# Between two LoRA layers and an attention loop: weight pieces, first keys, key norm, rope products and a gather in another order on four engines

**Profiler page.** How to read it: one execution, slowest core, us unless ns; L and a number is a source line. 1 busy time by engine, 2 the same in 40 slices (tenths; PEclk the granted TensorE clock), 3 DMA queues, 4 the chain that set the end, 5 groups by cost and what they waited for, 6 DMA issues and landing times.

```text
span 1226.2 us, 28250 instructions
## 1 busy us (share of the span) xinstructions
PE 1206.2 (98%) x7132; PEld 1053.3 (86%) x7132; DVE 892.2 (73%) x2228; ACT 749.4 (61%) x2012; POOL 730.1 (60%) x901
## 2 busy tenths in 40 slices
PE   8997999999999999999999999999999999999998
PEld 6876888888888888888888888888888888888887
DVE  5654877777777777777777777777777777777753
ACT  3524666666676666676666676666676666676631
POOL 4784656656666656666666666666666666663521
PEclk9999999999999999999999999999999999999999
DMA  6677755445554445554455454445555555553101
GB/s 209 227 283 237 212 166 144 139 150 167 153 165 140 143 149 167 152 167 137 143 153 167 152 163 139 146 152 166 153 157 143 142 156 162 157 154 74 40 17 52
DMA packets 235709, 186.77 MB, mean 152 GB/s; under 512 B 142362, under 2 KB 185122, under 8 KB 235682
## 3 DMA queue, kind: packets, MB, share of 16 engines
q1 hardware_dynamic: 225026, 148.68, 42.3%
q0 software_dynamic: 10080, 36.70, 8.7%
q10 hardware_dynamic: 576, 1.05, 0.2%
HBM read 143.39 MB, written 43.00 MB: 152 GB/s over the span
## 4 chain that ended last, share of the span: by engine, by line
PE 89%; POOL 3%; DMA 2%; SPq 2%; DVE 1%; issue 1%; ACT 0%; ACTq 0%; POOLq 0%; DVEq 0%
PE SP L78 12%; PE SP L79 12%; PE SP L80 12%; PE PP L1508 11%; PE MB L78 7%; PE MB L80 7%; PE MB L79 7%; PE MA L78 6%; PE MA L80 6%; PE MA L79 6%; PE SP L1470 2%; DMA chunk<-in_kv_chunks,chunk_rows 1%; POOL WL L162 1%; PE MB L1478 1%; DMA Wraw<-in_W 0%
## 5 line engine op out<-in xcount | busy, mean ns | idle before, releaser
L842 ACT ACTIVATE PH<-PP 128x512 fp32r<-128x512 f32 x320 | 190.3, 596 | 239.7 <-PE MA L80 173.8
L603 POOL TENSOR_SCALAR S<-S,rinv 128x640 f32<-128x640 f32 x256 | 204.5, 799 | 199.0 <-DVE rinv L1129 198.2
L1114 DVE CUSTOM_DVE_ANT_0 S<-SP,mask 128x640 f32<-128x640 f32 x256 | 209.7, 819 | 74.2 <-PE SP L80 66.4
L1133 DVE TENSOR_TENSOR PL<-PP,PH 128x512 fp32r<-128x512 f32 x320 | 218.8, 684 | 41.0 <-ACT PH L842 40.9
L831 ACT ACTIVATE S<-S,nbias,rstd 128x640 f32<-128x640 f32 x256 | 234.7, 917 | 9.5 <-DVE nbias L1123 9.4
L1508 PEld LDWEIGHTS PP<-ident,S 128*128 128x128 f32 x1280 | 155.7, 141 | 35.2 <-DVE PL L1133 0.8
L1508 PE MATMUL PP<-ident,S 128*128 128x128 f32 x1280 | 181.3, 272 | 0.6 <-DVE PL L1133 0.6
L78 PE MATMUL SP<-KTP,QTP 128*128 128x320 f32 x512 | 169.9, 332 | 1.0 <-DVE QTP L1100 0.6
L79 PE MATMUL SP<-KTP,QTP 128*128 128x320 f32 x512 | 158.4, 309 | 0.0
L80 PE MATMUL SP<-KTP,QTP 128*128 128x320 f32 x512 | 158.0, 309 | 0.0
L78 PE MATMUL MA<-PH,VH 128*128 128x512 f32 x320 | 141.7, 443 | 0.4 <-DVE PL L1133 0.3
(11 more groups left out here) (212 smaller groups left out, 2924.6 us busy)
## 6 DMA issues: line engine op xcount, KB each, us to landing
X<-x_parts SPq DMA_DIRECT2D x64, 512.0 KB, 4.2
Wraw<-in_W SPq DMA_DIRECT2D x63, 320.0 KB, 3.3
kT_pages<-chunk SPq DMA_DIRECT2D x66, 256.0 KB, 2.5
v_pages<-chunk SPq DMA_DIRECT2D x66, 256.0 KB, 2.8
KR<-kT_pages SPq DMA_DIRECT2D x64, 256.0 KB, 5.3
VR<-v_pages SPq DMA_DIRECT2D x64, 256.0 KB, 2.9
mask<-mask_rows SPq DMA_DIRECT2D x64, 128.0 KB, 3.2
x_parts<-KTP SPq DMA_DIRECT2D x12, 256.0 KB, 3.0
```

What stands on the lines that cost most here:

```text
L603: pool.tensor_scalar(S[:, j.half, h, :], S[:, j.half, h, :], rinv[:, j.half, h:h + 1], 1.0, ALU.mult, ALU.mult).then_inc(probs, 1)
L842: act.activation(P_parts(t)[0], pT_banks[t % 2], ACT.Copy).then_inc(p_high, 1)
L1114: dve.tensor_tensor_reduce(out=halves(S[:, j.half, h, :]), in0=halves(score_bank)[:, :, 0:NK // 2], in1=halves(mask[:, j.half, :]), scale=1.0,
L1133: dve.tensor_tensor(P_parts(t)[1], pT_banks[t % 2], f32(P_parts(t)[0]), ALU.subtract).then_inc(p_split, 1)
```

**Old kernel.**

| what | value |
|---|---|
| time, median of 3 runs | 1226.5 us (1225.52 to 1227.15) |
| the profiled execution's own time | 1227.87 us |
| its span | 1226.2 us |
| granted TensorE clock, mean | 0.998 |
| TensorE (PE) busy | 1206.2 us, 98% |
| VectorE (DVE) busy | 892.2 us, 73% |
| ScalarE (ACT) busy | 749.4 us, 61% |
| GpSimd (POOL) busy | 730.1 us, 60% |

**Task.**

```python
x = x + L0(x)   # x W^T + 2 * sum over 2 experts of gate * (x A_e^T) B_e
x = x + L1(x)   # x W^T + 0.5 * (x A[labeler]) B^T
x = x + L2(x)   # attention: 32 query heads, 8 key heads, D = 128
x = x + L3(x)   # x W^T + b + 2 * (x A[adapter]) B[adapter]

# L2, for each batch and key head
q = rope(rmsnorm(x Wq^T));  k = rope(rmsnorm(x Wk^T));  v = x Wv^T
k_all = concat([k_cache[block_table], k])      # 512 cached + 128 new keys
v_all = concat([v_cache[block_table], v])
scores = q @ k_all.T / sqrt(128);  masked where a cached key is past the length
o = softmax(scores) @ v_all;  out = o Wo^T
```

**Change tried.** It moves calls within the lists of SyncE, GpSimd, ScalarE and VectorE; TensorE's list stays as it is, and no operation is added or taken out. `load_piece(NPIECE)` is the load of the ninth piece, `AHEAD` is the tenth, `LEAD` is chunk 10.

```diff
--- before.py
+++ after.py
@@ -492,9 +492,6 @@
                     if k == 4:
                         sp.wait_ge(mask_made, 1)
                         sp.dma_start(mask_rows, mask[0:B, 0, 0:L]).then_inc(mask_stored, 16)
-                    if k == 5:
-                        sp.wait_ge(first_split, NPIECE - ON_DVE)
-                        load_piece(NPIECE)
                     for s in range(2 * k - 2, 2 * k):
                         if 0 < k < 5:
                             store_chunk(Step(0, s))
@@ -509,17 +506,18 @@
                         load_x(Step(0, k - 3))
                     if k == 4:
                         load_kT(Step(0, 0))
-                        load_kT(Step(0, 1))
-                        load_v(Step(0, 0))
+                        sp.wait_ge(first_split, NPIECE - ON_DVE)
+                        load_piece(NPIECE)
                         sp.wait_ge(mask_stored, 16)
                         load_mask(Step(0, 0))
+                        load_v(Step(0, 0))
+                        load_kT(Step(0, 1))
                         load_mask(Step(0, 1))
                         store_chunk(Step(0, NCH))
+                sp.wait_ge(w_split, 1)
+                load_piece(AHEAD)
                 load_x(Step(0, 2))
                 store_chunk(Step(0, NCH + 1))
-                sp.wait_ge(w_split, 1)
-                load_piece(AHEAD)
-                store_chunk(Step(0, LEAD))
                 store_x(B - 2)
                 load_v(Step(0, 1))
                 load_kT(Step(0, 2))
@@ -527,6 +525,7 @@
                 load_piece(AHEAD + 1)
                 load_x(Step(0, 3))
                 store_x(B - 1)
+                store_chunk(Step(0, LEAD))
                 load_mask(Step(0, 2))

             beginning()
@@ -754,13 +753,13 @@
                 k_rope_sums(Step(0, 0))
                 q_rope_sums(Step(0, 0))
                 norms(Step(0, 0))
+                split_piece(NPIECE, 1)
                 gather_chunk(Step(0, NCH + 1))
-                split_piece(NPIECE, 1)
-                gather_chunk(Step(0, LEAD))
                 split_piece(AHEAD, 2)
                 k_rope_sums(Step(0, 1))
                 q_rope_sums(Step(0, 1))
                 norms(Step(0, 1))
+                gather_chunk(Step(0, LEAD))
                 for h in range(REP):
                     normalise(Step(0, 0), h)

@@ -991,6 +990,7 @@
                 if k + 2 < B:
                     high_x(k + 2)
                 if k == 7:
+                    kv(Step(0, 0))
                     q_squares(Step(0, 0))
                 if k + 1 < B:
                     second_weight(k + 1)
@@ -1005,20 +1005,17 @@
                 if k == 0:
                     for i in range(KC + 1, 2 * KC + 1):
                         high_part(i)
-                elif k == 7:
-                    kT(Step(0, 0))
                 elif k in (2, 3):
                     for i in range(3):
                         high_first_piece(3 * k - 6 + i)
                 elif k in (4, 6):
                     high_first_piece(6 if k == 4 else 7)
-                if k == 6:
-                    kv(Step(0, 0))
                 if k == 7:
                     qT(Step(0, 0))
-                    knT(Step(0, 0))
+                    kT(Step(0, 0))
                     act.wait_ge(base_done, B)
                     w_high_part(NPIECE, 1)
+                    knT(Step(0, 0))

             def beginning():
                 act.dma_start(x_raw[0], v["xT"][:, 0, :, :].rearrange("p c t -> p (c t)")).then_inc(xT_in[0], 16)
@@ -1040,11 +1037,11 @@
                 high_x1(B - 1)
                 exp(first, 0)
                 high_low(B - 1)
+                w_high_part(AHEAD, 2)
                 exp(first, 1)
                 act.wait_ge(x_stored, 32 * (B - 2))
                 kT(second)
                 high_yT(B - 2)
-                w_high_part(AHEAD, 2)
                 kv(second)
                 exp(first, 2)
                 q_squares(second)
@@ -1358,6 +1355,8 @@
                 if k + 2 < B:
                     low_x(k + 2)
                 if k == 7:
+                    dve.wait_ge(tabs_done, 8)
+                    k_rope_mults(Step(0, 0))
                     q_rope_mults(Step(0, 0))
                 if k + 1 < B:
                     gate(k + 1)
@@ -1365,19 +1364,16 @@
                     low_low(k - 1)
                 if k > 1:
                     low_yT(k - 2)
+                add(k)
                 if k == 7:
-                    kT(Step(0, 0))
-                add(k)
+                    k_norm(Step(0, 0))
                 if k > 0:
                     add1(k - 1)
                 if 3 <= k < 3 + ON_DVE:
                     low_first_piece(k - 3)
-                if k == 6:
-                    dve.wait_ge(tabs_done, 8)
-                    k_rope_mults(Step(0, 0))
                 if k == 7:
                     qT(Step(0, 0))
-                    k_norm(Step(0, 0))
+                    kT(Step(0, 0))
                     knT(Step(0, 0))

             def beginning():
@@ -1403,7 +1399,6 @@
                 mask_max(first, 1)
                 negative_max(first, 1)
                 low_low(B - 1)
-                kT(second)
                 low_yT(B - 2)
                 k_rope_mults(second)
                 mask_max(first, 2)
@@ -1413,6 +1408,7 @@
                 mask_max(first, 3)
                 negative_max(first, 3)
                 inverse(first, 1)
+                kT(second)
                 inverse(first, 2)
                 k_norm(second)
                 add1(B - 1)
```

**Outcome.** Run time stayed within half a per cent, down by 0.22%.

The changed kernel takes 1223.84 us (median of 13 runs, 1222.83 to 1224.92) against 1226.83 us for the kernel before in the same runs: ratio 0.9978, 95% interval 0.997 to 0.9985, so 0.22% or about 3 us faster. The forecast was 6 us. The profiled executions show the same way, spans of 1222.4 and 1226.2 us.

A forecast was written before the change was run, and what follows sets the result against it. The bound was taken to be TensorE's standing still between layers and loop: 7.14 us of waits and 0.7 us of clock, ceiling 7.8 us, less 1.8 us given back, net 6 us: 1220.5 us, range 1216.5 to 1224.5.

The forecast's parts named there:

- three waits: Between the layers and the loop: TensorE's idle times of 2.14, 1.90 and 3.10 us, claimed to go, most of the last.
- 0.7 us of half clock: Between the layers and the loop: with shorter gaps the clock, 0.86 there, should stay up, gaining 0.7 us.
- ceiling of 7.8 us: Between the layers and the loop: the most the change could gain, waits and clock together, before anything comes back.
- the 2.14 us: First TensorE wait, for the low half of batch 6's input; should go because batch 6's split now comes first.
- The give-back: Part of the gain expected to come back through new waits on ScalarE and for the eleventh gather: 1.8 us, an estimate.
- two named causes: Tenth piece's conversion, ahead of three exponentials, may wait for its load; eleventh gather, ahead of four normalisations, for a store.
- the loop neither hides nor returns what is gained ahead of it: In the loop TensorE is busy 16.98 of 17.00 us, so an earlier start is an earlier end.
- The strongest way to the other side: Both new waits fall on TensorE in full: 11.6 us against 7.8 gained, 1230 us; chance of slower 0.05.
- the eleventh gather, put at 8.7 us: Ahead of the four normalisations: its wait for a stored chunk, 8.7 us if it fell on TensorE in full.
- the tenth piece, put at 2.9: Its conversion ahead of three exponentials: a wait for its load, 2.9 us if it fell on TensorE in full.

**Why the prediction had the way right and half the size.**

**The outcome.** The reordering made the kernel 0.22% faster, about 3 us, where 6 were forecast. The gain is that TensorE's three waits between the layers and the loop are gone and it comes 8.1 us earlier to the third score of the first attention step. More than half of that is given back: 3.6 us ahead of the first transposes of the probabilities, mainly because ScalarE now waits for the tenth weight piece, and 1.0 us between steps 1 and 2, where GpSimd's gather of chunk 11 cannot start before chunk 10 has been stored (0.4 us are won in between, so 4.2 in all). This is shown by a kernel that puts the conversion of the tenth piece back and moves that gather, and the store of chunk 11, behind more urgent work: 1221.58 us, ratio 0.9958 (0.9945 to 0.9972), which is 5.2 us of the 6 forecast.

**The three waits.** The prediction said that 2.14, 1.90 and 3.10 us of waits would go, and 0.7 us of half clock: a ceiling of 7.8 us. They went. TensorE's product of batch 6 starts at 90.46 us instead of 92.42, the first normed keys' transpose at 98.25 instead of 102.37, batch 7's product at 101.53 instead of 107.90, and the third attention score at 106.29 instead of 114.38, which is 8.1 us. That this comes so near to 7.8 is partly luck: a new wait of 0.63 us ahead of the first score stands against the sum, and 1.0 us of half clock stands for it, which the kernel before lost from 110 to 115 us, at a mean of 0.80, and which the prediction left out. Its window:

```profile
110.00:115.00 5.00, 5.00 (x31) 4.82 (x31) 1.79 (x5) 2.38 (x5) 0.96 (x1) 0.80 0.53 172
```

**One by one they are not worth their length.** The prediction summed the waits one by one. In the kernel before, the first key products and the copy that waits for them, alone moved behind batch 6's split, removed the 2.14 us and gained nothing: 1226.92 us, ratio 1.0003 (0.9994 to 1.0012). The next wait grew from 1.90 to 3.40 us, and though the three now summed to 4.18 us, the clock behind the longer gap stood at 0.59, 0.50 and 0.54 in the windows from 100 to 115 us, so that the third score came 0.9 us later. And with only GpSimd's list of the changed kernel put back to its old order, all of the gain was lost: 1227.98 us, ratio 1.0015 (1.0006 to 1.0024). There the ninth piece's low half stands behind a gather that waits 7.55 us for a store, the tenth load starts 4.6 us later, and TensorE waits 5.92 us. The prediction counted GpSimd's moves only as a cost; with the other lists as changed they are a part that the gain can't be had without. Which of the other moves could be left out was not tried.

**The give-back was mis-sized**, and this is the first of two steps that failed. It was put at 1.8 us, as an estimate without a row for its size; measured by TensorE's starts it is 8.1 - 3.9 = 4.2 us, of which 3.6 us are lost between the third score and the first transposes of the probabilities. Its two named causes did occur. ScalarE waited 3.7 us for the tenth piece, and TensorE 3.07 us at the fourth score; behind that wait the clock stood at a mean of 0.67 between 110 and 115 us, by the prediction's own way of pricing it 0.33 x 5 = 1.65 us, an estimate, for which the give-back held no term. With the conversion put back the wait was 0.70 us and the clock stayed at 1.00 there. The gather of chunk 10 stood for 1.07 us ahead of the normalisations, for which TensorE waited 1.38 us; with the gather behind them that wait was gone.

**The second step that failed** is the sentence that the loop neither hides nor returns what is gained ahead of it. From about 147 us on that is so. In steps 1 and 2 it is not: the chunk gather, its store and the next gather form a ring through one bounce buffer, and GpSimd and SyncE hold it in their ordered lists, with rope sums and weight loads behind. From the query transposes of step 1 to those of step 2 the changed kernel's lead falls from 4.9 to 3.9 us; with the gather of chunk 11 and its store out of the way it is 5.4 us at both. In the kernel before, the gather of chunk 11 started right behind the normalisations, waiting for nothing, and TensorE came for the rope sums behind it only at 136.24, so the ring was not seen. The gathers of chunks 10 and 11 on GpSimd's timeline of the kernel before:

```profile
113.58 0.96 POOL L570 DMA_INDIRECT chunk<-in_kv_chunks,chunk_rows  x1 [5.32 <-DMA v_pages<-chunk]
...
125.87 1.10 POOL L570 DMA_INDIRECT chunk<-in_kv_chunks,chunk_rows  x1 [0.17 <-issue]
```

And of the changed kernel:

```profile
117.04 1.07 POOL L569 DMA_INDIRECT chunk<-in_kv_chunks,chunk_rows  x1 [0.19 <-issue]
...
126.01 1.01 POOL L569 DMA_INDIRECT chunk<-in_kv_chunks,chunk_rows  x1 [4.12 <-DVE rt L1066]
```

The gather of chunk 11 starts no earlier, though TensorE is 4.5 us earlier, and it is now the ring that holds it; that the two starts are so close is chance, as GpSimd was at work until then before and idles 4.12 us now. The change itself had moved the ring back: chunk 10 is gathered behind step 1's rope sums and norms, at 117.04 instead of 113.58, and SyncE stores it at 122.28 instead of 117.55. The prediction counted the first of these places only as a delay of the normalisations. How the 1.0 us divides between the later gather, the later store and the earlier TensorE was not tried.

That is why the two named causes could not be won back by themselves. With the tenth conversion put back alone, TensorE was 2.6 us earlier at the first transposes of the probabilities, then waited 2.41 us for rope sums, and the kernel took 1224.41 us, ratio 0.9985 (0.9975 to 0.9996). With the gather of chunk 10 behind the normalisations it took 1227.62 (ratio 1.0011), with both 1226.37 (1.0). With the conversion back and the gather of chunk 11 late, the wait moved to the next link, a weight load behind the store of chunk 11, and cost 5.24 us: 1227.85 (1.0009). Only with that link out of the way too did the time come down, to 1221.58. With the ring's two moves (the gather of chunk 11 and its store later) but the conversion left as changed it was 1222.49 (0.9965, 0.9951 to 0.9979).

In shares, by TensorE's start of the query transposes in step 2: 149.11 us in the changed kernel, 147.60 with the ring's two moves, 145.77 with the conversion back as well. Of the first 1.5 us 0.5 are an earlier start that the moves do not explain, so the ring holds about 1.0 us and the tenth piece 1.8 us; the second showed no gain in time without the first. These shares are from one profiled execution each, and the one of the fastest kernel is the lowest of its five times (1220.66 us, median 1221.58). By the ratios the two steps are 1.6 and 0.9 us; the timed intervals of the changed kernel (0.997 to 0.9985) and of the one with the ring's two moves (0.9951 to 0.9979) overlap, and that of the kernel with both (0.9945 to 0.9972) touches the changed one's only at its edge. What the gather of chunk 10 ahead of the normalisations costs once the ring is out of the way was not tried; in the fastest kernel TensorE still waits 1.63 us for them.

The Trainium skill says, in "DMA: Bandwidth & Descriptors", section "Two DMAs through the same engine are not ordered", that the issuing engine has to wait on the first transfer's semaphore before it issues a dependent one. By that rule the ring can't be cut by dropping a wait, only by where the waits stand in the lists or by a second buffer, which was not tried. The traces show such a wait, as with the tenth conversion back the gather of chunk 11 idles 7.45 us and is released by the store; no run leaves it out.

**The strongest way to the other side**, in which both new waits fall on TensorE in full and the time is 1230 us, did not occur: the eleventh gather, put at 8.7 us, did not wait for a store at all (0.19 us of idle time before it); the tenth piece, put at 2.9, made ScalarE wait 3.69 us, and TensorE 3.07, of which 0.70 were left with the conversion put back.

**What to carry to other kernels.**

Waits of the busiest engine can be summed only if what releases each of them moves too; before a sum is taken, follow each engine's ordered list to the next fixed time behind the gap. Look one stage further than the stretch that is changed: a ring (gather, store, gather through one buffer) that has slack at today's pace becomes the bound when the rest comes earlier or one of its links is moved back, and the sign of it is an instruction that starts no earlier though its engine now idles before it (here the gather of chunk 11, 0.17 us of idle time before and 4.12 after). When a wait that was taken away brings nothing, look at the next wait and at the clock behind it before calling the first one harmless.

**What was not expected of the hardware.**

The clock is lost to some gaps and not to others. In the kernel before with the first key products moved alone, TensorE's clock after standing still for 3.40 us was 0.59, 0.50 and 0.54 in the three windows from 100 to 115 us, although TensorE was busy 3.13, 4.22 and 5.00 of 5 us in them; a 2.41 us gap lowered it too, in the changed kernel with the tenth conversion put back (a mean of 0.90 from 130 to 147 us), while gaps of 2.14 and 1.90 us in the kernel before left it at 1.00. At the lower of the two levels, 1.2 GHz, the 128x512 products follow each other every 0.42 us instead of 0.23 us (113.57 to 113.99 and 107.17 to 107.40 in the changed kernel). The Trainium skill describes this in "TensorE: Matmul & The Clock Gate", section "What's actually happening": a gate passes all or half of the pulses according to how busy TensorE has recently been. The two spacings agree as to the two levels.

A chunk's store can take twice as long in a busy stretch. In the kernel before, the store issued at 110.25 us released the next gather at 113.58 (3.3 us, DMA share 0.53 in that window); with the tenth conversion back, the one issued at 120.13 released it at 126.73 (6.6 us, DMA share 1.03). So an earlier gather of chunk 10, by 2.6 us, did not make the next gather earlier (126.73 against 126.01). The share alone does not set it: in the changed kernel the store issued at 122.28 us had released the next gather by 126.01 (3.7 us, DMA share 0.91).
